# GRU kernel on one core: half of each low-part subtraction moves from VectorE to GpSimd

## The chip, the core and the metric

The kernel runs on one core of one Trainium2 chip. Its time is the device time of one execution, in microseconds (us). Nothing runs on the other cores.

## What is computed

The reference has two stages, each added to its input. The first is an attention over two keys for each head: one learned, one from the conditioning vector. The second is a gated recurrence (GRU) over 64 steps of a batch of 64 with 256 features. Its output is added to its input:

```python
x = x + attention(x, cond)                     # softmax over two keys, 16 heads of 16
vz, vr, vh = cond @ C_z + b_z, cond @ C_r + b_r, cond @ C + b
xz, xr, xh = x @ W_z, x @ W_r, x @ W           # for all 64 steps at once

def step(h, t):
    z = sigmoid(xz[t] + h @ U_z + vz)
    r = sigmoid(xr[t] + h @ U_r + vr)
    hh = tanh(xh[t] + (r * h) @ U + vh)
    return (1 - z) * h + z * hh                # h starts at zero

x = x + all the states h
```

A step can't begin before the one before it has ended, and within a step `(r * h) @ U` can't begin before `h @ U_r` has ended.

## The kernel before, in words

Everything lies transposed: the 256 features are two blocks of 128 partitions (`k` or `m` = 0, 1; `KC` = 2), and the batch of 64 is the free dimension. One operand of a step is therefore 128 partitions x 2 blocks x 64 elements.

**Three stages.** From 0 to some 10 us inputs land and the small products are made. To about 60 us the attention runs, and meanwhile GpSimd (L749 to L779) scales the weights and splits them into parts of 16 bits. From about 61 us to the end the recurrence runs, in 16 groups of four steps (`GROUPS`, `GS`; position in the group is `v` = 0 to 3). The first and the last group are written out, the 14 between are a loop of two groups (`groups`, L213).

**Products in parts.** The recurrent products must be nearly fp32, while TensorE is fed 16-bit operands. So each moving operand is given as two f16 tiles: `h16[0]` is the state h rounded to f16, and `h16[1]` is what rounding left out (h minus `h16[0]`), the low part. For `r*h` they are `rh16[0]` and `rh16[1]`. In the profile both numbers are left out: they read `h` and `rh` there, and the fp32 values `hs` and `rh`. The weights have two or three parts. `recur` (L389) multiplies one part of the operand, block by block, with all the weight parts that it needs.

**TensorE's order in one step** (`group`, L408): `recur` for R and Z with the high part of h; then with the low part of block 0, then of block 1; a transpose of old outputs (L427); for `v` = 1 to 3 two input projections of the next group (`WHILE_RH`); then `recur` for the candidate C: 6 products with the high part of block 0 of r*h, 6 with the high part of block 1, then 8 with the low parts, of which the first 2 take block 0 and the next 2 take block 1; then 6 to 8 projections of the next group (`WHILE_H`), which stand between this step and the next. The last group has no projections. The order is written by hand. Each semaphore wait stands directly ahead of the first product that needs it.

**VectorE's order in one step** (`group`, L712). For r*h, `in_parts` (L697) issues:

```python
k=0:  rh16[0][0] = r_g[0] * h[0]     # waits for ScalarE's sigmoid of block 0   (L705)
k=1:  rh = r_g * h                   # whole, 128x128 fp32, both blocks         (L704)
      rh16[0][1] = r_g[1] * h[1]     # (L705)
k=0:  rh16[1][0] = rh[0] - rh16[0][0]   # low part of block 0, waits for L704   (L709)
k=1:  rh16[1][1] = rh[1] - rh16[0][1]   # low part of block 1, waits for L705   (L709)
```

Then come `keep` (L722), `zc` in two halves behind ScalarE's two tanh (L726), `in_parts` again for the new state (`hs` = zc - keep, with its parts in `h16`), and `y` (L739), the value that goes out. In the step with `v` = 0 of a loop group two subtractions of the next group's inputs (L659) are fitted in. At the very end the last state is one whole subtraction (L731), behind two waits.

ScalarE does the sigmoid of r in two halves (L554), of z in one piece (L559), the tanh in two halves (L570), and copies for later groups. GpSimd has nothing to do once the weights are split: its program ends at 43 us.

Of the kernel before, what the change touches and what calls it, by code (L numbers as in the profile page):

```python
# [36 lines left out]
ALU = mybir.AluOpType  # L37
# [7 lines left out]
GS = 4  # L45
# [11 lines left out]
def build(nc, x, condT_vectors, consts, W_qT, W_kv, W_proj, W_z, U_z, C_z, W_r, U_r, C_r, W, U, C_, out):  # L57
    B, T, D = x.shape
    KC = D // P
# [6 lines left out]
    with ExitStack() as ctx:  # L66
        def sb(name, shape, dt=F32):
            return ctx.enter_context(nc.sbuf_tensor(name, shape, dt))

        def sem(name):  # L70
            return ctx.enter_context(nc.semaphore(name))
# [42 lines left out]
        hs = sb("hs", [P, 2, KC, B])  # L114
        h16 = [sb(f"h16_{n}", [P, KC, B], F16) for n in range(2)]
# [3 lines left out]
        rh = sb("rh", [P, KC, B])  # L119
        rh16 = [sb(f"rh16_{n}", [P, KC, B], F16) for n in range(2)]  # L120
# [38 lines left out]
        hs_ready = sem("hs_ready")  # L159
        h16_ready = [[sem(f"h16_{n}_ready{k}") for k in range(KC)] for n in range(2)]  # L160
# [6 lines left out]
        rh_ready = sem("rh_ready")  # L167
        rh16_ready = [[sem(f"rh16_{n}_ready{k}") for k in range(KC)] for n in range(2)]
# [416 lines left out]
        def _(dve):  # L585
# [111 lines left out]
            def in_parts(whole, a, b, op, a_ready, a_count, whole_ready, parts, parts_ready, count):  # L697

                for k in range(KC):
                    dve.wait_ge(a_ready[k], a_count)
                    if k == KC - 1:
                        nc.vector.tensor_tensor(whole, a[:], b, op).then_inc(whole_ready, 1)  # L704
                    nc.vector.tensor_tensor(parts[0][:, k], a[:, k], b[:, k], op).then_inc(parts_ready[0][k], 1)  # L705
                for k in range(KC):

                    dve.wait_ge(whole_ready if k == 0 else parts_ready[0][k], count)
                    nc.vector.tensor_tensor(parts[1][:, k], whole[:, k], parts[0][:, k],  # L709
                                            ALU.subtract).then_inc(parts_ready[1][k], 1)  # L710

            def group(grp, par, first=False, last=False):  # L712
                for v in range(GS):
# [3 lines left out]
                    if not (first and v == 0):  # L717
                        in_parts(rh[:], r_g, prev, ALU.mult, r_ready, one_more, rh_ready, rh16, rh16_ready, one_more)
# [9 lines left out]
                    if last and v == GS - 1:  # L728
                        for k in range(KC):
                            dve.wait_ge(zc_ready[k], one_more)  # L730
                        nc.vector.tensor_tensor(now, zc[:], keep[:], ALU.subtract).then_inc(hs_ready, 1)  # L731
                        dve.wait_ge(hs_ready, two_more)
                    else:
                        in_parts(now, zc, keep[:], ALU.subtract, zc_ready, one_more,
                                 hs_ready, h16, h16_ready, two_more)
# [14 lines left out]
        def _(pool):  # L750
# [12 lines left out]
            for g in (R, C, Z):  # L763
# [14 lines left out]
                if g != Z:  # L778
                    copy(u_part[g][-1][:], w_rec[g][:]).then_inc(w_split, 1)  # L779


# [1 line left out]
_VECTORS = ["L0_cond_b_q", "L0_cond_no_op_k", "L0_cond_no_op_v", "L0_cond_b_kv", "L0_cond_b_proj",  # L783
# [35 lines left out]
```

## Time and profile before

| what | value |
|---|---|
| device time, median of 3 executions (271.37 to 278.05) | 271.58 us |
| span of the profiled execution, first to last instruction | 268.9 us |
| median time less that span | 2.7 us |
| TensorE busy, share of the span | 252.9 us, 94% |
| VectorE busy | 193.2 us, 72% |
| ScalarE busy | 131.5 us, 49% |
| GpSimd busy | 23.1 us, 9% |
| granted TensorE clock, mean of the span (1 is 2.4 GHz) | 0.990 |

A row of the timeline reads: start in us, duration in us, engine, line, operation, output <- input, shape, count. Instructions of one kind that follow each other are merged into one row, which then spans all of them; they overlap a little, so a row of two is shorter than two durations. PE is the matmul, PEld the load of its weights. A weight load can't begin before the semaphore of the operand that goes with it is there, so the loads show most sharply when TensorE went on. When a window is asked, loads that ended before it are left out, so the row's start is that of the first load still running. Square brackets give the idle time ahead of a row and who ended it.

### The profile page before, as it was taken

What the parts mean: (1) busy time and instruction counts of PE and PEld (TensorE: products, weight loads), DVE (VectorE), ACT (ScalarE), POOL (GpSimd) and SP (SyncE); (2) the same over time, 40 slices, a digit from 0 to 9 for tenths busy, and PEclk for the clock granted to TensorE, in tenths of its full rate; (3) what the DMA queues carried; (4) which work ended last, traced back from release to release, by engine and by line L of the source; (5) the groups of instructions that cost most, each with busy time, mean ns of one, the idle gap of its engine ahead of it and who ended that gap; (6) DMA issues with size and microseconds to landing.
All of it is one profiled execution on the core that took longest, in us unless ns stands there. A gap on an engine that the chain in (4) does not pass through costs nothing.

```text
span 268.9 us, 11140 instructions
## 1 busy us (share of the span) xinstructions
PE 252.9 (94%) x4358; PEld 233.3 (87%) x4358; DVE 193.2 (72%) x977; ACT 131.5 (49%) x487; POOL 23.1 (9%) x27
## 2 busy tenths in 40 slices
PE   8899999999999999999999999999999999999760
PEld 4899999999898989898999999898989898989640
DVE  2438746755787888878787878787887878787760
ACT  1048244463646463746464555646463746464330
POOL 0019994000000000000000000000000000000000
PEclk9999999999999999999999999999999999999995
DMA  7999650000000100000000000000000000000001
GB/s 215 256 251 203 141 93 2 0 4 0 2 28 22 30 18 27 18 24 19 19 19 19 19 19 21 19 25 18 25 18 27 18 24 19 19 19 19 22 24 38
DMA packets 12223, 12.16 MB, mean 45 GB/s; under 512 B 432, under 2 KB 12208, under 8 KB 12208
## 3 DMA queue, kind: packets, MB, share of 16 engines
q1 hardware_dynamic: 11664, 11.42, 17.8%
q10 hardware_dynamic: 544, 0.52, 0.6%
q8 instruction: 11, 0.18, 0.3%
q14 instruction: 4, 0.03, 0.1%
HBM read 7.75 MB, written 4.19 MB: 44 GB/s over the span
## 4 chain that ended last, share of the span: by engine, by line
PE 85%; DVE 5%; ACT 3%; issue 2%; DMA 2%; SPq 1%; DVEq 0%; ACTq 0%
PE ps L370 68%; PE ps L361 5%; PE ps L345 3%; PE ps L427 2%; PE ps L320 2%; DMA w_cond<-in_L_cond_C 2%; DVE rh L705 2%; ACT r_g L554 2%; PE ps L290 1%; PE ps L281 1%; PE ps L303 1%; ACT nproj L488 1%; DVE xT L652 1%; PE ps L298 1%; DVE w1m L638 1%
## 5 line engine op out<-in xcount | busy, mean ns | idle before, releaser
L370 PE MATMUL ps<-h,u 128*128 128x64 f16 x2016 | 71.2, 193 | 2.2 <-DVE h L705 2.2
L370 PEld LDWEIGHTS ps<-h,u 128*128 128x128 bf16 x2016 | 63.8, 98 | 6.4 <-DVE h L705 2.5
L370 PE MATMUL ps<-rh,u 128*128 128x64 f16 x1260 | 58.8, 194 | 2.8 <-DVE rh L705 2.6
L370 PEld LDWEIGHTS ps<-rh,u 128*128 128x128 bf16 x1260 | 46.2, 98 | 13.6 <-issue 5.0
L370 PE MATMUL ps<-x_hi,w_lo 128*128 128x256 f32 x192 | 52.3, 294 | 0.0
L370 PE MATMUL ps<-x_hi,w_hi 128*128 128x256 f32 x192 | 51.6, 301 | 0.0
L554 ACT ACTIVATE r_g<-ps 128x64 f32<-128x64 f32 x126 | 21.5, 222 | 59.0 <-PE ps L370 57.3
L705 DVE TENSOR_TENSOR rh<-r_g,hs 128x64 f16<-128x64 f32 x126 | 28.0, 222 | 23.1 <-ACT r_g L554 22.3
L370 PE MATMUL ps<-x_lo,w_hi 128*128 128x256 f32 x192 | 40.6, 294 | 0.0
L570 ACT ACTIVATE c_g<-ps 128x64 f32<-128x64 f32 x128 | 21.9, 223 | 34.0 <-PE ps L370 34.0
L726 DVE SCALAR_TENSOR_TENSOR zc<-z_g,c_g 128x64 f32<-128x64 f32 x128 | 23.1, 222 | 19.5 <-ACT c_g L570 19.5
L370 PEld LDWEIGHTS ps<-x_hi,w_lo 128*128 128x128 f32 x192 | 36.9, 192 | 0.0
L370 PEld LDWEIGHTS ps<-x_hi,w_hi 128*128 128x128 f32 x192 | 35.7, 192 | 0.2 <-ACT ps L528 0.2
L528 ACT COPY ps<-vcond 128x512 f32<-128x512 f32 x50 | 29.4, 591 | 2.0 <-DVE xT L652 1.4
L370 PEld LDWEIGHTS ps<-x_lo,w_hi 128*128 128x128 f32 x192 | 30.0, 192 | 0.0
L705 DVE TENSOR_TENSOR h<-zc,keep 128x64 f16<-128x64 f32 x126 | 27.5, 218 | 0.0
L559 ACT ACTIVATE z_g<-ps,unscale 128x128 f32<-128x128 f32 x64 | 23.6, 369 | 1.6 <-PE ps L370 1.1
L709 DVE TENSOR_TENSOR rh<-rh,rh 128x64 f16<-128x64 f32 x126 | 22.3, 218 | 0.0
L709 DVE TENSOR_TENSOR h<-hs,h 128x64 f16<-128x64 f32 x126 | 22.2, 218 | 0.0
L427 PE MATMUL ps<-cst,y 128*128 128x128 f32 x62 | 19.0, 307 | 0.0
L722 DVE SCALAR_TENSOR_TENSOR keep<-z_g,hs 128x128 f32<-128x128 f32 x64 | 18.2, 284 | 1.1 <-ACT z_g L559 1.1
L739 DVE SCALAR_TENSOR_TENSOR y<-hs,xT 128x128 f32<-128x128 f32 x64 | 18.2, 285 | 0.0
(69 smaller groups left out, 271.6 us busy)
## 6 DMA issues: line engine op xcount, KB each, us to landing
xn<-in_x SPq DMA_DIRECT2D x8, 512.0 KB, 9.0
out<-turned_back SPq DMA_DIRECT2D x32, 128.0 KB
wkv<-in_L_cond_W_kv ACTq DMA_DIRECT2D x2, 256.0 KB, 3.8
w_cond<-in_L_cond_C_r SPq DMA_DIRECT2D x1, 256.0 KB, 4.3
w_cond<-in_L_cond_C_z SPq DMA_DIRECT2D x1, 256.0 KB, 4.6
w_cond<-in_L_cond_C SPq DMA_DIRECT2D x1, 256.0 KB, 5.1
wqT<-in_W_qT SPq DMA_DIRECT2D x1, 256.0 KB, 5.4
wp<-in_L_cond_W_proj SPq DMA_DIRECT2D x1, 256.0 KB, 5.7
```

The source lines that it names most:

```text
L361: i = mm(bank[:, :, gl * GB:(gl + 1) * GB], nproj[:, gh * 4 + gl, m * P:(m + 1) * P], w1m[:, gh * 4 + gl], start=(gl == 0), stop=True, ski ...
L370: return mm(dst, lhsT, rhs, start=False, stop=False, skip_group_check=True)
L427: i = nc.tensor.transpose(ps[:, YT_BANK, (v % 2) * P:(v % 2 + 1) * P], y[:, (v // 2 + 1) % 2, v % 2].rearrange("p t b -> p (t b)"), ident)
L528: nc.scalar.copy(gate_both(g, par, 0, GS).rearrange("p k (t b) -> p k t b", t=GS), vcond[:, g].rearrange("p k (u b) -> p k u b", u=1).broa ...
L554: nc.scalar.activation(r_g[:, m], gate(R, m, par, v), ACT.Sigmoid, scale=1 / H_SCALE).then_inc(r_ready[m], 1)
L559: nc.scalar.activation(z_g[:], gate_both(Z, par, v), ACT.Sigmoid, scale=unscale[:, 0:1]).then_inc(z_ready, 1)
L570: nc.scalar.activation(c_g[:, m], gate(C, m, par, v), ACT.Tanh, scale=1 / H_SCALE).then_inc(c_ready[m], 1)
L705: nc.vector.tensor_tensor(parts[0][:, k], a[:, k], b[:, k], op).then_inc(parts_ready[0][k], 1)
L709: nc.vector.tensor_tensor(parts[1][:, k], whole[:, k], parts[0][:, k], ALU.subtract).then_inc(parts_ready[1][k], 1)
L722: nc.vector.scalar_tensor_tensor(out=keep[:], in0=z_g[:], scalar=1.0, in1=prev, op0=ALU.subtract, op1=ALU.mult)
L726: nc.vector.scalar_tensor_tensor(out=zc[:, k], in0=z_g[:, k], scalar=H_SCALE, in1=c_g[:, k], op0=ALU.mult, op1=ALU.mult).then_inc(zc_ready ...
L739: nc.vector.scalar_tensor_tensor(out=y[:, slot, :, v % 2], in0=now, scalar=1 / H_SCALE, in1=xT[:, :, bass.ds(t, 1), :].rearrange("p k t b ...
```

## The change

In `in_parts`, the loop over the two low-part subtractions goes; VectorE keeps that of block 1 (`KC - 1`) alone. That of block 0 is made by GpSimd, whose program gets a loop over the same groups and steps: for each step one subtraction for r*h and one for the new state. The remaining subtraction on VectorE now has two waits ahead of it, for the whole and for the high part of block 1, where it had one; that for the whole stood at the removed one. The new GpSimd subtraction has two waits as well.

```diff
--- before
+++ after
@@ in_parts
                     nc.vector.tensor_tensor(parts[0][:, k], a[:, k], b[:, k], op).then_inc(parts_ready[0][k], 1)
-                for k in range(KC):
-
-                    dve.wait_ge(whole_ready if k == 0 else parts_ready[0][k], count)
-                    nc.vector.tensor_tensor(parts[1][:, k], whole[:, k], parts[0][:, k],
-                                            ALU.subtract).then_inc(parts_ready[1][k], 1)
+                dve.wait_ge(whole_ready, count)
+                dve.wait_ge(parts_ready[0][KC - 1], count)
+                nc.vector.tensor_tensor(parts[1][:, KC - 1], whole[:, KC - 1], parts[0][:, KC - 1],
+                                        ALU.subtract).then_inc(parts_ready[1][KC - 1], 1)
@@ gpsimd, behind the split of the weights
+            def first_rest(whole, whole_ready, parts, parts_ready, count):
+                pool.wait_ge(parts_ready[0][0], count)
+                pool.wait_ge(whole_ready, count)
+                tt(parts[1][:, 0], whole[:, 0], parts[0][:, 0], ALU.subtract).then_inc(parts_ready[1][0], 1)
+
+            def group(grp, par, first=False, last=False):
+                for v in range(GS):
+                    t = GS * grp + v
+                    one_more, two_more = value(pool, t + 1), value(pool, t + 2)
+                    if not (first and v == 0):
+                        first_rest(rh, rh_ready, rh16, rh16_ready, one_more)
+                    if not (last and v == GS - 1):
+                        first_rest(hs[:, v % 2], hs_ready, h16, h16_ready, two_more)
+
+            groups(pool, group)
```

Here is how VectorE's program stands before, in a loop group at the step `v` = 1, from the first half of r*h to the parts of the new state. `rh_0` and `h_0` are the high parts, `rh_1` and `h_1` the low parts. In brackets are the semaphores that an instruction waits for. An instruction carries one wait itself; where two are named, the first stands in a wait instruction of its own ahead of it.

```order
L705 TENSOR_TENSOR rh_0<-r_g,hs 128x64 [waits r_ready0]
L704 TENSOR_TENSOR rh<-r_g,hs 128x128 [waits r_ready1]
L705 TENSOR_TENSOR rh_0<-r_g,hs 128x64
L709 TENSOR_TENSOR rh_1<-rh,rh_0 128x64 [waits rh_ready]
L709 TENSOR_TENSOR rh_1<-rh,rh_0 128x64 [waits rh16_0_ready1]
L722 SCALAR_TENSOR_TENSOR keep<-z_g,hs 128x128 [waits z_ready]
```

The same place after the change:

```order
L705 TENSOR_TENSOR rh_0<-r_g,hs 128x64 [waits r_ready0]
L704 TENSOR_TENSOR rh<-r_g,hs 128x128 [waits r_ready1]
L705 TENSOR_TENSOR rh_0<-r_g,hs 128x64
L708 TENSOR_TENSOR rh_1<-rh,rh_0 128x64 [waits rh16_0_ready1,rh_ready]
L721 SCALAR_TENSOR_TENSOR keep<-z_g,hs 128x128 [waits z_ready]
```

One subtraction is gone from between L705 and the low part of block 1, and the wait for `rh16_0_ready1`, which the subtraction carried, is now a wait instruction of its own ahead of it. The new state's `h_1` has the same form.

GpSimd's program ended before with the split of the last weights; these are its last rows:

```order
L771 TENSOR_TENSOR w_lo<-w_in,w_hi 128x512 [waits split]
L773 CAST u_0<-w_rec 128x512
L775 TENSOR_TENSOR u_1<-w_rec,u_0 128x512 [waits split]
L66 UNCONDITIONAL_BRANCH
```

After the change it goes on through the recurrence; from the loop:

```order
L783 TENSOR_TENSOR rh_1<-rh,rh_0 128x64 [waits rh_ready,rh16_0_ready0]
L781 REGISTER_ALU
L783 TENSOR_TENSOR h_1<-hs,h_0 128x64 [waits hs_ready,h16_0_ready0]
L783 TENSOR_TENSOR rh_1<-rh,rh_0 128x64 [waits rh_ready,rh16_0_ready0]
L781 REGISTER_ALU
```

Here the wait that stands in an instruction of its own is the one for the whole (`rh_ready`, `hs_ready`). The programs of TensorE and ScalarE are the same before and after.

## Rows read from the trace of the kernel before

**Rows 1.** The page: span, and busy time by engine
```profile
span 268.9 us, 11140 instructions
PE 252.9 (94%) x4358; PEld 233.3 (87%) x4358; DVE 193.2 (72%) x977; ACT 131.5 (49%) x487; POOL 23.1 (9%) x27
```

**Rows 2.** The page: the chain that ended last
```profile
PE 85%; DVE 5%; ACT 3%; issue 2%; DMA 2%; SPq 1%; DVEq 0%; ACTq 0%
```

**Rows 3.** The waits: who, for whom, us in total, times, longest
```profile
PEld ps L370 <- DVE h L705: 2.5, 3, 0.8
PE ps L370 <- DVE rh L705: 2.6, 15, 0.2
```

**Rows 4.** Timeline of DVE: r*h and its parts, a step with v = 2
```profile
145.85 0.28 DVE L704 TENSOR_TENSOR rh<-r_g,hs 128x128 f32<-128x128 f32 x1
146.06 0.22 DVE L705 TENSOR_TENSOR rh<-r_g,hs 128x64 f16<-128x64 f32 x1
146.19 0.35 DVE L709 TENSOR_TENSOR rh<-rh,rh 128x64 f16<-128x64 f32 x2
```

**Rows 5.** Timeline of PEld, same step, in four windows: high 0, high 1, low 0, low 1
```profile
145.99 0.23 PEld L370 LDWEIGHTS ps<-rh,u 128*128 128x128 bf16 x6
...
146.33 0.14 PEld L370 LDWEIGHTS ps<-rh,u 128*128 128x128 bf16 x3
...
146.49 0.13 PEld L370 LDWEIGHTS ps<-rh,u 128*128 128x128 bf16 x2
...
146.60 0.23 PEld L370 LDWEIGHTS ps<-rh,u 128*128 128x128 bf16 x6
```

**Rows 6.** Timeline: all loads with the new state, behind v = 1 and behind v = 3
```profile
144.66 0.99 PEld L370 LDWEIGHTS ps<-h,u 128*128 128x128 bf16 x32
...
147.68 1.07 PEld L370 LDWEIGHTS ps<-h,u 128*128 128x128 bf16 x32
```

**Rows 7.** Timeline behind v = 1: DVE's state and parts, PEld at low 0, low 1
```profile
144.38 0.28 DVE L704 TENSOR_TENSOR hs<-zc,keep 128x128 f32<-128x128 f32 x1
144.58 0.22 DVE L705 TENSOR_TENSOR h<-zc,keep 128x64 f16<-128x64 f32 x1
144.72 0.35 DVE L709 TENSOR_TENSOR h<-hs,h 128x64 f16<-128x64 f32 x2
...
145.11 0.19 PEld L370 LDWEIGHTS ps<-h,u 128*128 128x128 bf16 x4
...
145.17 0.16 PEld L370 LDWEIGHTS ps<-h,u 128*128 128x128 bf16 x3
```

**Rows 8.** Timeline of DVE at the end: one subtraction behind two waits
```profile
260.33 0.36 DVE L726 SCALAR_TENSOR_TENSOR zc<-z_g,c_g 128x64 f32<-128x64 f32 x2 [0.38 <-ACT c_g L570]
260.79 0.29 DVE L731 TENSOR_TENSOR hs<-zc,keep 128x128 f32<-128x128 f32 x1
```

**Rows 9.** Timeline of DVE: tiny instructions, each waiting for the one before
```profile
22.64 0.16 DVE L677 RECIPROCAL scale<-unscale 128x1 f32<-128x1 f32 x1
22.84 0.15 DVE L679 TENSOR_SCALAR u_scale<-scale 128x1 f32<-128x1 f32 x1
```

**Rows 10.** Timeline: a DVE result, then POOL, which waits for it
```profile
11.15 0.68 DVE L619 TENSOR_REDUCE u_max<-w_rec 128x1 f32<-128x512 f32 x1
11.96 0.38 POOL L761 PARTITION_ALL_REDUCE u_top<-u_max  x1 [11.53 <-DVE u_max L619]
```

**Rows 11.** Timeline of POOL: a small instruction, and steps of the weight split
```profile
0.24 0.10 POOL L794 MEMSET const-float32-0.0<- 128x1 f32 x1 [0.24 <-issue]
...
25.51 1.16 POOL L777 TENSOR_TENSOR w_rec<-w_rec,u 128x512 f32<-128x512 f32 x1
26.74 0.95 POOL L779 CAST u<-w_rec 128x512 bf16<-128x512 f32 x1
```

**Rows 12.** Timeline of DVE: two-input instructions beside GpSimd's
```profile
25.88 1.34 DVE L638 TENSOR_TENSOR w1m<-w,cst 128x512 f32<-128x512 f32 x1 [1.04 <-ACT w L503]
...
34.99 0.69 DVE L638 TENSOR_TENSOR w1m<-w,cst 128x512 f32<-128x512 f32 x1 [1.30 <-ACT w L503]
```

## The prediction

> **What bounds the kernel now.** I read the page first, for who is busy. TensorE is at it for 94% of the span and VectorE for 72% [rows 1], and 85% of the chain that ended last is TensorE's, 5% VectorE's [rows 2]. So removing VectorE's work as such gains nothing: what counts is when a result of VectorE lets TensorE go on. The list of waits shows few of those: 15 times for the first half of r*h, and 3 times for the new state in the last group, which has no projections to fill the gap [rows 3]. But it lists only idle time between busy spans, and matmul records overlap, so short stalls hide in it. They show in the timeline of the weight loads, set beside VectorE's.
>
> In the step of [rows 4] the whole r*h is written at 145.85 + 0.28 = 146.13; call this W. The high part of block 1 is done at 146.06 + 0.22 = 146.28. The two low parts start at 146.19 and, the pair taking 0.35 with 0.22 for each, at 146.32; they end at 146.41 and 146.54. TensorE loads six weights from 145.99, 0.03 apart; then it stands until the high part of block 1 is there, and loads on from 146.33, which is 0.05 after 146.28 [rows 5]. The first two loads with low parts start at 146.49. The next would come 0.06 later, at 146.55, but comes at 146.60: again 0.05 to 0.06 behind its operand, at 146.54. So **the low part of block 1 is what TensorE waits for**, about 0.05 us each time. The low part of block 0 is there at 146.41 + 0.05 = 146.46, and its use is at 146.49.
>
> This holds for r*h in 63 steps (the first has none). For the new state it depends on what is ahead. Behind `v` = 3 the 32 loads take 1.07 us, behind `v` = 1 0.99 [rows 6]: the former has the same stalls. Those are 15 places, and 3 in the last group. In the other 45 TensorE comes late: low part 1 is there at 144.72 + 0.35 + 0.05 = 145.12 and is used at 145.17, low part 0 is used at 145.11, 0.45 after W (144.66) [rows 7]. So there are 63 + 15 + 3 = 81 tight places, and 45 with 0.05 us to spare for block 1.
>
> **The change, part by part.**
>
> *Removed: 126 subtractions of 0.22 us on VectorE.* They start 0.13 apart, so some 126 x 0.13 = 16 us of its time come free. Worth of that: nearly nothing. What stands behind is `keep` or `y`, neither waited for by TensorE here. The low part of block 1 could gain from an empty slot ahead of it only if the slot held it back. It starts at 146.32, 0.04 after its operand was done at 146.28, and between tiny instructions the same handover takes 22.64 + 0.16 = 22.80 to 22.84, also 0.04 [rows 9]. From the two places I bound the gain by 0.02, taking rounding in, times 81: 1.6 us at most. Taken: 0, since the second wait (next) eats it.
>
> *Added on VectorE: the wait for the high part of block 1 becomes an instruction of its own*, the late one of the two. The trace has one place of this form, the last state: the two halves of `zc` end at 260.33 + 0.36 = 260.69, and the subtraction behind two waits starts at 260.79, 0.10 later [rows 8]. With its wait in the instruction itself it is 0.04 to 0.05. So low part 1 starts 0.05 us later, at 146.38 for 146.32, ends at 146.60 and lets TensorE go at 146.65. Queued behind it on VectorE are `keep` and `y`, which have time. In the 81 tight places TensorE goes on 0.05 later, and nothing gives that back, since it is busy from there to the next handover: 81 x 0.052 = 4.2 us. In the other 45 the 0.05 to spare swallow it: 0. Bounds: 0 per place, if the wait costs nothing beside the one before (total 0), and 0.10, if none of it overlaps (8 us).
>
> *Added on GpSimd: the low part of block 0.* The trace of before has no such small subtraction on it. It starts behind W. From a VectorE result GpSimd started after 11.96 - (11.15 + 0.68) = 0.13 [rows 10]; from one of its own, 25.51 + 1.16 = 26.67 to 26.74, after 0.07 [rows 11]. The late wait is again in an instruction of its own, so I take 0.14, between 0.10 and 0.19. Duration: 512 elements take 1.16, one element 0.10 [rows 11]; on a line through both, 64 take 0.10 + 63 x 0.0021 = 0.23. The bounds are 0.10, as for one element, and 1.16, as for 512; 64 is much nearer the first. Handover to TensorE 0.05 to 0.08. Sum: W + 0.14 + 0.23 + 0.06 = W + 0.43; with small steps added at each place W + 0.50.
>
> The time by which it is needed: block 1 lets TensorE go at 146.65 = W + 0.52, and two loads of 0.03 each stand ahead of it, so W + 0.46. In the 45 others it is W + 0.45. So GpSimd is in time by 0.03, with no more than that. Below W + 0.45 it costs nothing; beyond, each 0.01 costs up to 126 x 0.01 = 1.3 us.
>
> A page of the Trainium skill bears on the duration: "GPSIMD Engine Reference", section "Performance versus the Vector engine", gives 4497 ns for 2048 elements of such an operation. With this trace's 1.16 for 512 an estimate from the two is 0.19 us for 64, 0.04 less than mine; by it GpSimd would be in time by 0.07 and the sum would stay.
>
> *Both engines at SBUF.* VectorE's two-input instruction of 0.69 took 1.34 when it started at 25.88 inside GpSimd's subtraction from 25.51 to 26.67, while another at 34.99 was not lengthened [rows 11, 12]. So the one that comes second can be held, here until 25.88 + 1.34 - 0.69 = 26.53, 0.14 before the other's end. For us GpSimd reads from W + 0.14, to W + 0.37 - 0.14 = W + 0.23; VectorE's low part 1 starts at W + 0.25. They just miss each other. I allow 0.01 a place, 0.8 us.
>
> **Sum.** 4.2 + 0.8 = 5.0 us on 268.9, which is 273.9; with the 2.7 us by which the median lies over the span, 276.6. I round to 276.5, or 1.8% over 271.58. A change below 2% (5.4 us) is about what a measurement can't tell from none.
>
> **The rivals.**
>
> *GpSimd is the later one (slower).* Its half reaches TensorE after W + 0.46. Place: the first load with a low part. It decides from 0.03 us more than I count. For it: three of its steps are bounded only from other operations, and the late wait costs on it too. Against: the line through 0.10 and 1.16. If it comes at W + 0.50, 0.04 to 0.05 late, that is 81 x 0.04 + 45 x 0.05 = 5.5 us on top of 4.2: 281.3. At W + 0.54 it is 286.
>
> *The engines block each other (slower).* If GpSimd starts late, at W + 0.19, it reads until W + 0.28 or to its end at W + 0.42, and VectorE's low part 1, due at W + 0.25, is held by 0.03 to 0.17. With 0.06 on 81 places: 4.9 on top, and 45 x 0.06 = 2.7 more: 283. For it [rows 12], first row; against it the second. The Trainium skill ("SBUF — State Buffer", "Who interferes with whom") says that a VectorE instruction with two SBUF inputs contends with a GpSimd one that reads SBUF, and that the later "fully blocks". The first row agrees, with 1.34 for 0.69.
>
> *The extra wait costs nothing (no change).* It is decoded while the high part is still being written, and GpSimd is in time: 271.6 to 273. For it, only that [rows 8] is a single place; against it, that very place.
>
> *Faster.* The emptied slot lets low part 1 start up to 0.02 us earlier and the wait is free: 81 x 0.02 = 1.6 us, 270. It can't exceed 2%: all of TensorE's stalls at low part 1 are 81 x 0.05 = 4 us.
>
> **How the numbers follow.** My forecast, 273 to 279: 0.42. GpSimd later: 0.28, blocking: 0.13, both beyond 278. No cost: 0.14. Faster: 0.03. Of the forecast a little under a third lies over 277.0, the 2% bound, so slower is 0.28 + 0.13 + 0.12, less a few hundredths for mild cases, 0.50; same 0.48; faster by over 2%: 0.02, for something that I don't see. The range leaves out the faster case and half of no cost below, and the late half of GpSimd's beyond: 272.8 to 286.
>
> **What would show it.** In the profile after: the low part of block 1 starts 0.09 to 0.10 us behind the end of the high part of block 1 (right), or 0.04 (the wait is free). GpSimd's subtraction starts at W + 0.14 and takes about 0.23; if it takes over 0.27 or starts after W + 0.18, GpSimd is the bound, and the loads with low part 0 stand for it, in the 45 roomy places too, where the 32 loads would take over 0.99. VectorE's low parts longer than 0.22 would mean blocking. VectorE's busy time falls by some 16 us whatever the total does. I'm wrong if the time is under 273, or if TensorE's stalls at the handovers are as before.

## The result, and the profile after

The changed kernel takes 285.5 us in the profiled execution, span 283.4, where the kernel before took 271.6, span 268.9: **5% slower**. The ratio of three executions of each (285.5, 285.7 and 289.7 us against 271.4, 271.6 and 271.7) is 1.057, with a 95% interval of 1.043 to 1.071. The forecast of 276.5 was too low by 9 us: it gave the change 1.8%, and the change cost nearly three times that. One remark is needed for the numbers below: in many executions of every kernel the granted clock of the whole span was 0.95 to 0.97 in place of 0.99 and the time 5 to 11 us longer, all of it ahead of the recurrence, so totals are compared between executions near 0.99, often one per experiment, while the rows of an experiment are those of its profiled execution, of either kind.

Beside each total therefore stands a second number, **the recurrence**: the stretch from the first to the last start of the whole r*h (L704) in that experiment's own trace. In all of these traces the granted clock in it is 1.00. It is 195.2 us before the change and 208.9 after.

The page of the changed kernel, span and busy time, answers to [rows 1]:

```profile
span 283.4 us, 11477 instructions
PE 267.7 (94%) x4358; PEld 240.2 (85%) x4358; DVE 194.8 (69%) x851; ACT 131.8 (47%) x487; POOL 61.7 (22%) x153
```

VectorE has 126 instructions fewer and is as busy as before: 194.8 us for 193.2. The time that should have come free was eaten by something. The groups by output tile show by what. Columns: count, duration in ns as min/median/max, first and last start.

```profile
L704 DVE TENSOR_TENSOR rh<-r_g,hs x63: 283/286/289, 64.5 to 273.4; 128x128 f32<-128x128 f32 x63
L708 DVE TENSOR_TENSOR rh<-rh,rh x63: 252/292/296, 65.0 to 273.9; 128x64 f16<-128x64 f32 x63
L783 POOL TENSOR_TENSOR rh<-rh,rh x63: 304/307/309, 64.9 to 273.8; 128x64 f16<-128x64 f32 x63
```

The remaining low part on VectorE takes 0.292, where the same subtraction took 0.218 (0.35 for the pair in [rows 4]); GpSimd's takes 0.307. The whole r*h (L704) starts first at 64.5 and last at 273.4, which is 208.9 us; before it was 63.9 to 259.1, 195.2 us. So 13.7 of the 14.5 us lie inside the recurrence, and 0.6 ahead of it, in the stage of the loads and the attention.

One step with `v` = 2 in the timeline, VectorE and GpSimd, then TensorE's weight loads in two windows (low part of block 0, low part of block 1); this answers to [rows 4, 5]:

```profile
148.92 0.29 DVE L704 TENSOR_TENSOR rh<-r_g,hs 128x128 f32<-128x128 f32 x1
149.12 0.22 DVE L705 TENSOR_TENSOR rh<-r_g,hs 128x64 f16<-128x64 f32 x1
149.35 0.31 POOL L783 TENSOR_TENSOR rh<-rh,rh 128x64 f16<-128x64 f32 x1 [1.24 <-DVE rh L704]
149.44 0.29 DVE L708 TENSOR_TENSOR rh<-rh,rh 128x64 f16<-128x64 f32 x1
...
149.71 0.11 PEld L370 LDWEIGHTS ps<-rh,u 128*128 128x128 bf16 x2
...
149.79 0.20 PEld L370 LDWEIGHTS ps<-rh,u 128*128 128x128 bf16 x5
```

W is 148.92 + 0.29 = 149.21. GpSimd starts at W + 0.14 and ends at 149.66, W + 0.45; its half is used at 149.71, W + 0.50. VectorE's low part starts at 149.44, 0.10 behind its operand (149.12 + 0.22 = 149.34), and ends at 149.73; it is used at 149.79, W + 0.58, where it was W + 0.47. All the loads of a step show the price:

```profile
152.41 0.96 PEld L370 LDWEIGHTS ps<-rh,u 128*128 128x128 bf16 x20
154.23 1.20 PEld L370 LDWEIGHTS ps<-h,u 128*128 128x128 bf16 x32
155.83 0.90 PEld L370 LDWEIGHTS ps<-rh,u 128*128 128x128 bf16 x20 [0.33 <-issue]
157.72 1.06 PEld L370 LDWEIGHTS ps<-h,u 128*128 128x128 bf16 x32
```

The new state behind `v` = 3 takes 1.20 for 1.07 and in the roomy places 1.06 for 0.99 [rows 6]. For r*h the row before was

```profile
158.59 0.83 PEld L370 LDWEIGHTS ps<-rh,u 128*128 128x128 bf16 x20
161.76 0.77 PEld L370 LDWEIGHTS ps<-rh,u 128*128 128x128 bf16 x20 [0.34 <-issue]
```

so 0.13 more at either kind. The sum is 81 tight places x 0.13 + 45 roomy x 0.07 = 13.7 us, which is the difference inside the recurrence.

The sum is round, and it hides one thing. From one whole result to the next the two traces differ by 0.127 at most places of r*h, but by 0.21 (once by 0.46) at seven of the 63, those with `v` = 3 in the first of the loop's two groups. There both engines start late behind their wait instruction, GpSimd at W + 0.23 to 0.24 (once W + 0.49) and VectorE at W + 0.36 (once W + 0.62). TensorE stands for GpSimd's half first, W + 0.58 in this step (W is 165.99), and then for VectorE's, which ends at W + 0.61:

```profile
166.22 0.30 POOL L783 TENSOR_TENSOR rh<-rh,rh 128x64 f16<-128x64 f32 x1 [1.32 <-DVE rh L704]
...
166.57 0.31 PEld L370 LDWEIGHTS ps<-rh,u 128*128 128x128 bf16 x8 [0.17 <-POOL rh L783]
```

Together these seven places cost 0.9 us more than seven others. Why both engines start late there stays open.

### The profile page after: what moved, and what is told of

The parts are those of the page before. It is cut to its first block, busy times and chain, and to the rows that moved or that the text cites. A ratio compares the mean times of both kernels' runs of the same rounds, so it can differ in the third digit from the quotient of the medians.

```text
span 283.4 us, 11477 instructions
## 1 busy us (share of the span) xinstructions
PE 267.7 (94%) x4358; PEld 240.2 (85%) x4358; DVE 194.8 (69%) x851; ACT 131.8 (47%) x487; POOL 61.7 (22%) x153
## 4 chain that ended last, share of the span: by engine, by line
PE 77%; DMA 5%; DVE 5%; SPq 4%; issue 3%; ACT 3%; POOL 1%; DVEq 0%; POOLq 0%
PE ps L370 66%; DMA xn<-in_x 5%; PE ps L361 5%; PE ps L345 3%; SPq L227 2%; ACT r_g L554 2%; DVE rh L705 2%; PE ps L320 2%; PE ps L427 2%; SPq L232 1%; POOL rh L783 1%; DVE xT L652 1%; DVE rh L704 1%; DVE zc L725 1%; DVE x_lo L659 0%
## 5 line engine op out<-in xcount | busy, mean ns | idle before, releaser
L370 PE MATMUL ps<-h,u 128*128 128x64 f16 x2016 | 76.4, 194 | 2.2 <-DVE h L705 2.2
L370 PEld LDWEIGHTS ps<-h,u 128*128 128x128 bf16 x2016 | 67.5, 98 | 8.0 <-DVE h L705 2.5
L370 PE MATMUL ps<-rh,u 128*128 128x64 f16 x1260 | 67.0, 195 | 3.5 <-DVE rh L705 2.6
L370 PEld LDWEIGHTS ps<-rh,u 128*128 128x128 bf16 x1260 | 48.8, 98 | 19.9 <-issue 5.0
L554 ACT ACTIVATE r_g<-ps 128x64 f32<-128x64 f32 x126 | 21.6, 223 | 63.9 <-PE ps L370 63.9
L783 POOL TENSOR_TENSOR h<-hs,h 128x64 f16<-128x64 f32 x63 | 19.3, 306 | 111.5 <-DVE hs L704 111.5
L705 DVE TENSOR_TENSOR rh<-r_g,hs 128x64 f16<-128x64 f32 x126 | 28.0, 222 | 20.6 <-ACT r_g L554 20.3
L783 POOL TENSOR_TENSOR rh<-rh,rh 128x64 f16<-128x64 f32 x63 | 19.3, 307 | 80.3 <-DVE rh L704 80.3
L705 DVE TENSOR_TENSOR h<-zc,keep 128x64 f16<-128x64 f32 x126 | 27.7, 220 | 0.0
L708 DVE TENSOR_TENSOR rh<-rh,rh 128x64 f16<-128x64 f32 x63 | 18.2, 289 | 7.6 <-DVE rh L705 1.8
L708 DVE TENSOR_TENSOR h<-hs,h 128x64 f16<-128x64 f32 x63 | 18.3, 291 | 6.5
```

The lines of the kernel that those rows point to most:

```text
L370: return mm(dst, lhsT, rhs, start=False, stop=False, skip_group_check=True)
L554: nc.scalar.activation(r_g[:, m], gate(R, m, par, v), ACT.Sigmoid, scale=1 / H_SCALE).then_inc(r_ready[m], 1)
L708: nc.vector.tensor_tensor(parts[1][:, KC - 1], whole[:, KC - 1], parts[0][:, KC - 1], ALU.subtract).then_inc(parts_ready[1][KC - 1], 1)
L783: tt(parts[1][:, 0], whole[:, 0], parts[0][:, 0], ALU.subtract).then_inc(parts_ready[1][0], 1)
```

## The experiments

The question is why the low part of block 1 on VectorE lasts 0.07 longer. **The port theory**: GpSimd's subtraction, in progress when VectorE's begins, keeps it from going on until some 0.14 before GpSimd's end. **The rivals**: the extra wait instruction alone is the cost and adds to the rest; or TensorE simply waits for GpSimd's result.

**VectorE's waits swapped.** Changed kernel, with

```diff
-                dve.wait_ge(whole_ready, count)
                 dve.wait_ge(parts_ready[0][KC - 1], count)
+                dve.wait_ge(whole_ready, count)
```

> The changed kernel with VectorE's two waits ahead of the low part of block 1 swapped, so that the late one is in the instruction and the early one (for the whole) stands alone. Theory A, the port decides: GpSimd's subtraction starts 0.145 behind W and takes 0.307, and holds VectorE's until 0.14 before its own end, W + 0.31, whenever VectorE's began. Then the low part of block 1 starts 0.04 to 0.05 earlier, at W + 0.19, but takes 0.33 to 0.34 in place of 0.29, ends at the same W + 0.53, and the time stays within 1 us of the changed kernel's 285.5. Theory B, the extra wait adds to the rest: 0.05 less at 81 tight and 45 other places, 4 to 6 us less, 280 to 281.

Measured: 284.9 us, span 282.7, against 285.5; the recurrence is 208.9 us, as in the changed kernel. Here are GpSimd's and VectorE's subtractions in its timeline:

```profile
150.62 0.28 DVE L704 TENSOR_TENSOR rh<-r_g,hs 128x128 f32<-128x128 f32 x1
...
151.05 0.30 POOL L783 TENSOR_TENSOR rh<-rh,rh 128x64 f16<-128x64 f32 x1 [1.23 <-DVE rh L704]
151.08 0.36 DVE L708 TENSOR_TENSOR rh<-rh,rh 128x64 f16<-128x64 f32 x1
```

In this step VectorE's starts at W + 0.18 (151.08 less 150.90). As medians over all places it starts 0.07 earlier than in the changed kernel, at W + 0.17 for W + 0.24, takes 0.36 for 0.29, and ends at W + 0.53 in both. The start doesn't matter; GpSimd's end does. So in the changed kernel the extra wait costs nothing, since it lies inside the time for which the instruction would be held anyway.

**Only the wait.** Kernel before, nothing on GpSimd:

```diff
-                    dve.wait_ge(whole_ready if k == 0 else parts_ready[0][k], count)
+                    dve.wait_ge(whole_ready, count)
+                    if k == KC - 1:
+                        dve.wait_ge(parts_ready[0][k], count)
```

> The kernel before, both low parts on VectorE and nothing on GpSimd, with the changed kernel's two waits ahead of the low part of block 1. By the term of my prediction, 0.05 us at 81 tight places: 4.2 us slower, span 273.1. The rival, that a wait is decoded ahead and costs nothing: within 0.5 us of before. The low part of block 1 should start 0.10 behind the end of its high part, with 0.218 as its duration.

Measured: 276.6 us, span 274.4, against 271.1 to 271.9 of the kernel before on the same chip: 5 us more. The recurrence is 199.9 us, 4.7 more.

```profile
152.00 0.41 DVE L711 TENSOR_TENSOR rh<-rh,rh 128x64 f16<-128x64 f32 x2
...
155.03 0.90 PEld L370 LDWEIGHTS ps<-rh,u 128*128 128x128 bf16 x20
```

The pair of low parts spans 0.41 for 0.35, and the 20 loads take 0.90 for 0.83. So the wait has about the price that the prediction gave it, 0.06 at 81 places, when it stands alone.

**GpSimd's waits swapped, and both.** Changed kernel, with `pool.wait_ge(whole_ready, count)` ahead of the other wait, which puts it into the subtraction itself:

> The changed kernel with GpSimd's two waits swapped: the wait for the whole is in the subtraction itself. Theory A (port): GpSimd starts 0.05 to 0.07 earlier, at W + 0.08 to 0.09, ends at W + 0.39, holds VectorE only until W + 0.25, where its low part 1 starts anyway (W + 0.24). So this takes 0.22 to 0.23 again, and TensorE goes on 0.06 earlier at 126 places: 7 us less than 285.5, about 278.5. Theory B (GpSimd's duration of 0.307 is what is late, not the port): low part 0 reaches TensorE 0.06 earlier, but VectorE's low part 1 still takes 0.29 and the time falls by less than 1 us.

Measured: 277.0 us, span 274.9 (another execution had 279.3, 277.1). The recurrence is 201.1 us, 7.8 less than after the change, where 7 were expected.

```profile
151.44 0.28 DVE L704 TENSOR_TENSOR rh<-r_g,hs 128x128 f32<-128x128 f32 x1
...
151.81 0.30 POOL L783 TENSOR_TENSOR rh<-rh,rh 128x64 f16<-128x64 f32 x1 [1.18 <-DVE rh L704]
151.97 0.23 DVE L708 TENSOR_TENSOR rh<-rh,rh 128x64 f16<-128x64 f32 x1
```

W is 151.72, GpSimd starts at W + 0.09 and ends at W + 0.39; VectorE's starts at W + 0.25, 0.14 before that end, and takes 0.23. The theory that GpSimd's lateness alone counts had 0.29 here, and falls.

With both swapped:

> The changed kernel with both pairs of waits swapped. Theory A (port): VectorE's low part 1 starts at W + 0.18 to 0.19 and is held until W + 0.25, so it takes 0.28 and ends at W + 0.47, as in the run with GpSimd's waits alone swapped: within 1 us of that, about 278. Theory B (waits add up): 4 to 6 us less than that run, 273 to 275.

Measured: 276.5 us, span 274.4, within 0.6 of the run before it; the recurrence is 200.2 us for 201.1, and nearly all of that difference lies at the seven places named above. VectorE's starts earlier and is held for the difference:

```profile
151.56 0.29 DVE L704 TENSOR_TENSOR rh<-r_g,hs 128x128 f32<-128x128 f32 x1
...
151.92 0.31 POOL L783 TENSOR_TENSOR rh<-rh,rh 128x64 f16<-128x64 f32 x1 [1.17 <-DVE rh L704]
152.01 0.30 DVE L708 TENSOR_TENSOR rh<-rh,rh 128x64 f16<-128x64 f32 x1
```

So the price of the wait (5 us alone) and that of the port don't add; the later of two ends decides.

**GpSimd beside, nobody waiting for it.** Kernel before, with this in GpSimd's loop; `side_done` only orders its own writes to `side`:

```diff
+                pool.wait_ge(side_done, before)
+                pool.wait_ge(parts_ready[0][0], count)
+                pool.wait_ge(whole_ready, count)
+                tt(side[:, 0:B], ident[:, 0:B], u_part[Z][0][:, 0, 0:B], ALU.subtract).then_inc(side_done, 1)
```

> The kernel before, with a subtraction of the same size added on GpSimd at the places of the changed kernel, behind the same two waits. It reads constants and writes a tile of its own; nobody waits for it, and VectorE still makes both low parts. Theory A (the port alone costs): VectorE's low part 1, due at W + 0.19, is held until 0.14 before GpSimd's end, W + 0.31: its duration rises from 0.218 to 0.34, TensorE goes on 0.12 later at 81 places and 0.07 at 45, 13 us slower than before, as much as the change itself. Rival (what costs is that TensorE waits for GpSimd's result): within 1 us of before.

Measured: 277.4 us, span 275.3, against 272.0 (269.8): 5.5 us more, less than half of the 13 expected, and not the rival's nothing. The recurrence is 201.4 us, 6.2 more. The two places differ:

```profile
151.27 0.48 DVE L711 TENSOR_TENSOR h<-hs,h 128x64 f16<-128x64 f32 x2
151.37 0.31 POOL L789 TENSOR_TENSOR side<-cst,u 128x64 f16<-128x64 f32 x1 [1.26 <-DVE hs L706]
...
152.82 0.35 DVE L711 TENSOR_TENSOR rh<-rh,rh 128x64 f16<-128x64 f32 x2
152.94 0.40 POOL L789 TENSOR_TENSOR side<-cst,u 128x64 f16<-128x64 f32 x1 [1.26 <-DVE rh L706]
```

The pair's second half starts 0.13 behind the first. At the new state (first two rows) GpSimd starts at 151.37, 0.03 to 0.04 ahead of VectorE's second half; it keeps its 0.31, and the pair takes 0.48 for 0.35. At r*h GpSimd starts at 152.94, 0.01 to 0.02 ahead of the second half, and then it is GpSimd that is held: 0.40 for 0.31, VectorE's pair 0.35. VectorE was held at 70 of the 126 places: 56 of the state and 14 of r*h, and at those 14 GpSimd had the lead of 0.04. Of the 70, 28 are tight (14 of r*h, 14 of the state behind `v` = 3) and 42 roomy: 28 x 0.13 + 42 x 0.07 = 6.6 us, near the 6.2 of the recurrence. So either engine can be the one held, and some hundredths of a microsecond decide which. The operands of this subtraction are no one else's in the loop, so it isn't a shared tile that makes the engines wait.

**The same, earlier.** The waits of GpSimd swapped in that kernel:

> The kernel before with the added subtraction of GpSimd on constants, as in the run beside, but with its two waits swapped, so that it starts 0.06 earlier and, at r*h too, ahead of VectorE's low part of block 1. Nobody waits for it. Port theory, with its rule that VectorE is held until 0.14 before GpSimd's end: GpSimd at W + 0.08 to 0.11, end W + 0.39 to 0.41, so VectorE's low part 1, due at W + 0.19, takes 0.28 to 0.31 in place of 0.218 at both places; TensorE goes on 0.06 to 0.09 later at 81 places, 0.02 to 0.05 at 45: 6 to 9 us more, 277.5 to 280.5. Rival (which of the two is held depends on something else): at r*h VectorE keeps 0.218 and GpSimd is lengthened, as in the run beside: 3 to 4 us more at most.

Measured: 282.8 us, span 280.7, some 11 us over the 271.0 to 272.7 of the kernel before. The recurrence is 206.3 us, 11.1 more. Now VectorE is held at all 126 places:

```profile
150.50 0.47 DVE L711 TENSOR_TENSOR rh<-rh,rh 128x64 f16<-128x64 f32 x2
150.59 0.31 POOL L789 TENSOR_TENSOR side<-cst,u 128x64 f16<-128x64 f32 x1 [1.22 <-DVE rh L706]
...
152.31 0.46 DVE L711 TENSOR_TENSOR h<-hs,h 128x64 f16<-128x64 f32 x2
152.34 0.35 POOL L789 TENSOR_TENSOR side<-cst,u 128x64 f16<-128x64 f32 x1 [1.44 <-DVE hs L706]
```

That is more than the 6 to 9 us expected. The size was missed because at the state GpSimd begins while VectorE's first low part still reads: GpSimd is held by 0.05 first (0.35 for 0.31), ends later, and then holds the second. At r*h it starts later than I reckoned, 0.13 behind W. The rule itself, VectorE on again 0.14 before GpSimd's end, holds at both: 152.69 less 0.14 is 152.55, and VectorE, which needs 0.22, ends at 152.77.

This run accounts for the change without anyone waiting for GpSimd. Here VectorE's low part ends at W + 0.52, in the changed kernel at W + 0.53 (medians, 0.012 apart): 11.1 + 126 x 0.012 + 0.9 for the seven places is 13.5 us, against 13.7.

**The same, later.** That subtraction behind a wait for `parts_ready[1][KC - 1]`, the low part of block 1:

> The same added subtraction on GpSimd, but behind a wait for the low part of block 1, so that it runs beside keep or y on VectorE, which TensorE doesn't wait for. Theory A (the port, at that moment only): keep and y are lengthened, and the time is within 1.5 us of before. Rival (any work of GpSimd in the loop slows the chain, by its semaphores or by TensorE's clock): slower by 5 us or more.

Measured: 271.5 us, span 269.3, as before (272.0, 269.8); the recurrence is 195.5 us for 195.2. GpSimd does all its work in this run and is also in VectorE's way, but elsewhere:

```profile
149.88 0.52 POOL L788 TENSOR_TENSOR side<-cst,u 128x64 f16<-128x64 f32 x1 [1.11 <-DVE rh L711]
150.15 0.40 DVE L724 SCALAR_TENSOR_TENSOR keep<-z_g,hs 128x128 f32<-128x128 f32 x1
```

`keep` takes 0.40 for 0.28 and nobody notices. So neither GpSimd's work as such nor its semaphores cost anything; the moment does.

**Sizes on GpSimd.** Subtractions of six sizes at the end of the split of the weights, four of each, each waiting for the one before:

> The kernel before, with 24 subtractions added on GpSimd behind the split of the weights, each behind a wait for the one before, in sizes of 1, 16, 64, 128, 256 and 512 elements a partition, four times over, into a tile that nobody reads. The line of my prediction (0.10 at one element, 1.16 at 512) gives 0.10, 0.13, 0.23, 0.36, 0.63, 1.16. The changed kernel's 0.307 at 64 speaks for a higher start: with 1.16 at 512, a slope of 0.0019 and 0.19 at one element, 0.21 at 16, 0.43 at 128, 0.67 at 256. Some will be longer, where VectorE's two-input instructions of the attention hold them.

Groups by form, mean ns of one in the last column but one:

```profile
L784 POOL TENSOR_TENSOR side<-w_rec,u 128x512 f16<-128x512 f32 x4 | 4.7, 1172 | 0.3
...
L784 POOL TENSOR_TENSOR side<-w_rec,u 128x64 f16<-128x64 f32 x4 | 1.5, 386 | 0.3
L784 POOL TENSOR_TENSOR side<-w_rec,u 128x16 f16<-128x16 f32 x4 | 1.2, 300 | 0.3
...
L784 POOL TENSOR_TENSOR side<-w_rec,u 128x1 f16<-128x1 f32 x4 | 1.2, 289 | 0.2
```

These means hold waiting beside VectorE. The first of one element and the first of 64 were not held:

```profile
43.82 0.19 POOL L784 TENSOR_TENSOR side<-w_rec,u 128x1 f16<-128x1 f32 x1
...
44.38 0.30 POOL L784 TENSOR_TENSOR side<-w_rec,u 128x64 f16<-128x64 f32 x1
```

At one element two of the four took 0.192, at 64 three of the four 0.305, as in the loop. A subtraction of one element thus costs 0.19 and not the 0.10 of a MEMSET [rows 11].

**The order of TensorE.** If the low part of block 1 is what TensorE waits for, also in the kernel before, more work ahead of it must help. Kernel before, with

```diff
-                        recur(C, par, v, 1, (0, 1), rh16, rh16_ready, one_more, c_pre)
+                        recur(C, par, v, 1, (0,), rh16, rh16_ready, one_more)
+                        recur(C, par, v, 1, (1,), rh16, rh16_ready, one_more, c_pre)
```

A first measurement gave 269.9 against 272.0; it was repeated:

> The same kernel as in the run with the low products by block (4 of block 0, then 4 of block 1), timed more often. There the stall at the low part of block 1 was gone (20 loads of r*h in 0.70 for 0.74), so 63 x 0.035 = 2.2 us faster than before: 269.3 for 271.5. If the later signal for the tanh of block 0 costs it again: no difference.

Measured: 269.3 to 270.3 in five executions against 271.0 to 272.7 in four, ratio 0.994, interval 0.991 to 0.997. The loads of r*h take 0.80 for 0.83, and the recurrence 193.6 us for 195.2. It is 0.6% faster than the kernel before, and so the fastest up to here. The gain comes at the roomy places, some 0.04 each; behind `v` = 3, where the state is what TensorE waits for, the step is 0.02 longer.

**A projection in the longer stall.** On top of it, one projection (`BETWEEN`) from behind the candidate goes between the high parts of r*h at `v` = 1 and 2:

```diff
                         recur(C, par, v, 0, (0,), rh16, rh16_ready, one_more)
+                        if BETWEEN[v] and not last:
+                            project(C, BETWEEN[v], 1 - par)
```

> That kernel, and one projection of those behind the candidate's products put between the high part of block 0 and of block 1 of r*h, in the steps with v = 1 and 2 (30 steps), where TensorE stands 0.18 for the high part of block 1. A projection takes 0.12. If TensorE is what bounds those steps, and the new state is there 0.12 or more ahead of its use, it is 30 x 0.12 = 3.5 us faster still: 266. The new state was there 0.14 ahead before, and the low products by block take up to 0.06 of that; so 30 x 0.08 = 2.4, 267, is as likely. Rival: the state becomes what TensorE waits for at once, no gain.

Measured: 271.4 us, and the recurrence is 195.2 us for 193.6, so 1 to 2 us are lost again. The projection filled the gap, but the state became what TensorE waits for: behind those steps the 32 loads take the 1.07 of the tight places.

```profile
152.86 1.07 PEld L370 LDWEIGHTS ps<-h,u 128*128 128x128 bf16 x32
155.98 1.07 PEld L370 LDWEIGHTS ps<-h,u 128*128 128x128 bf16 x32
```

**The change again.**

> The changed kernel again, for a second measurement beside the kernel before on one chip: 13.9 us more by the sum over the places (81 x 0.126 and 45 x 0.081), so 285.5 for 271.5, a ratio of 1.051; the interval of the first, 1.043 to 1.071, had one long execution among three.

Measured: 286.4 us, span 284.1, for an expected 285.5. The recurrence is 208.5 us, for 208.9.

## Why the prediction was wrong

*What bounds the kernel: right.* TensorE waits for the low part of block 1 at 81 tight places and has 0.05 to spare at 45; the changed kernel's 0.13 and 0.07 per place, and the gain from more work ahead of that operand, show it.

*Removed work is worth nothing*: no run shows this term by itself, and nothing was gained. The sign that went with it failed: VectorE's busy time, said to fall by 16 us, rose by 1.6, since the remaining subtractions are longer, at 0.29, and without overlap with the one ahead.

*The extra wait, 4.2 us: right in size, wrong in its place.* Alone it costs 4.7 to 5 us. In the changed kernel it costs nothing, as taking it out of the way showed (208.9 us of recurrence either way).

*GpSimd's start at W + 0.14: right* (a median of 0.145; at seven places of r*h later).

***GpSimd's duration, 0.23: this is the step that failed.*** It was drawn on a line from a MEMSET of one element, which reads nothing, to a subtraction of 512. Measured 0.307, with a start price of 0.19 where I had 0.10. The estimate of 0.19 from the 4497 ns for 2048 elements that the Trainium skill gives ("GPSIMD Engine Reference", "Performance versus the Vector engine") was further off still. From that 0.08 two things follow, and both effects had been named as rivals:

- GpSimd's half reached TensorE at W + 0.50, and the deadline was W + 0.46. What the first rival said happened, but it didn't decide, since VectorE's half had moved later too.
- With the rule of the port, VectorE was held until W + 0.45 - 0.14 = W + 0.31 and not W + 0.23, so they no longer "just missed each other": 0.06 to 0.07 a place in place of the 0.01 that I allowed. This is what the second rival said, though it had put it down to a late start of GpSimd, and the start was on time. It is the one that decided, by a little: the low part of block 1 is used at W + 0.58, while GpSimd's half with its two loads would have let it go at W + 0.56.

Carried through: VectorE goes on at W + 0.31 and not at W + 0.25, where its low part stood in my sum. That is 0.06 at all 126 places, 7.6 us where the sum had 0.8; taking the hold away, by GpSimd's swapped waits, gave back 7.8. The recurrence, then, is 5.9 us for the wait and the seven places, where the sum had 4.2, and 7.8 for the hold: 13.7.

*The port rule from [rows 12] was right*: on again 0.14 before the other's end, in the changed kernel at all 126 places and in four experiments. The Trainium skill ("SBUF — State Buffer", "Who interferes with whom") says that whichever issues first gets the shared ports for the whole instruction, and that the other "fully blocks". The run beside agrees in that one engine is held and the other keeps its time, and that either can be the one. It doesn't agree in two points, and in these the measurement decides: VectorE went on 0.14 before GpSimd's end in the trace, not at it, and GpSimd, with a start 0.01 to 0.02 ahead in the trace, was the one held. What the runs here show is the hold; that a port makes it is the skill's account.

The two rivals were counted as alternatives with a price each, 281.3 and 283. They have one cause, GpSimd's duration, and when it is 0.08 longer both effects appear. That 285.5 lies just under the upper end of 286 is luck: that end was the price of GpSimd's half reaching TensorE at W + 0.54, and it came at W + 0.50, which was priced at 281.3.

## What to carry to other kernels

Moving half of a chained elementwise pair to GpSimd runs the two engines on the same operands at the same moment, and there two-input instructions hold each other: ask first at which time the other engine reads, not how much it is relieved. Time a small GpSimd operation from one of its own kind, with inputs, since its start price is most of it. And when an instruction waits for two things, see to it that the late wait is the one inside the instruction. On GpSimd, exchanging two lines gave back 8 of the 14 us here; on VectorE the late wait outside cost 5 us when it stood alone, and nothing where the instruction was held anyway.

## What the runs showed of the hardware

- A wait instruction of its own, for the late operand, ahead of a VectorE instruction made it start 0.10 behind that operand, in place of 0.05, at every place of the run with only the wait. GpSimd started at W + 0.145 in the changed kernel and at W + 0.080 with its waits swapped.
- A GpSimd subtraction of two inputs took 0.19 at one element, 0.305 at 64 and 1.16 at 512 a partition.
- VectorE's low part ended 0.08 behind GpSimd's subtraction that held it, and takes 0.22 when free: it went on 0.14 before GpSimd's end (the changed kernel at all 126 places, and four experiments).
- A VectorE subtraction and a GpSimd one that started close together weren't slowed alike. With GpSimd 0.04 ahead it kept its 0.31 and VectorE's took 0.35 for 0.22; with GpSimd 0.01 to 0.02 ahead it took 0.40 and VectorE's kept its time.
